# One more PSUM bank for the attention scores, one fewer for the work that shares banks

### Which function is being tuned?

```python
q = rmsnorm(xn @ q_a_w.T, q_a_ln_w) @ q_b_w.T            # 16 heads of 128 + 64 columns
c_kv, k_rope = split(xn @ kv_a_w.T)
kv = rmsnorm(c_kv, kv_a_ln_w) @ kv_b_w.T
q_rope, k_rope = rotate(q_rope), rotate(k_rope)
scores = einsum('bhqd,bhkd->bhqk', q_full, k_full) * SCALING
attn = softmax(where(causal, scores, min))
s = einsum('bhqk,bhkd->bhqd', attn, v).reshape(...) @ o_w.T
return x + s * silu(moe(xn))
```

### What was edited?

The scores get three banks instead of two, the two output banks and the mixing bank move up by one, and the work jobs share two banks instead of three. Counts of semaphores follow.

```diff
-    score_bank, out_bank, mix_bank = bank[0:2], bank[2:4], bank[4]
-    WORK = (5, 6, 7)
+    score_bank, out_bank, mix_bank = bank[0:3], bank[3:5], bank[5]
+    WORK = (6, 7)
...
-                    act.wait_ge(s_scores_free, 2 + u + 1)
+                    act.wait_ge(s_scores_free, 3 + u + 1)
...
-            for free, count in ((s_scores_free, 2), (s_probs, 4), (s_mix_free, 1), (s_out, 2), (s_lo, 4),
+            for free, count in ((s_scores_free, 3), (s_probs, 4), (s_mix_free, 1), (s_out, 2), (s_lo, 4),
...
-                    dve.tensor_tensor_reduce(out=probs[:, h % 2, home(t)], in0=score_bank[s % 2][:, 0:N],
+                    dve.tensor_tensor_reduce(out=probs[:, h % 2, home(t)], in0=score_bank[s % 3][:, 0:N],
...
-                    if s < 2:
+                    if s < 3:
...
-                        ins = pe.matmul(score_bank[s % 2][:, 0:P], qt_f[:, g % 2, j, :], keyt_f[:, b % 2, :],
+                        ins = pe.matmul(score_bank[s % 3][:, 0:P], qt_f[:, g % 2, j, :], keyt_f[:, b % 2, :],
...
-                        ins = three(score_bank[s % 2][:, 0:N], qt_h[:, g % 2, j, rows], qt_l[:, g % 2, j, rows],
+                        ins = three(score_bank[s % 3][:, 0:N], qt_h[:, g % 2, j, rows], qt_l[:, g % 2, j, rows],
```

### What did one profiled run look like?

The page is one execution under the profiler, slowest core; times in us unless marked ns, Lnnn a source line. Parts: engine busy times, 40 slices in busy tenths (PEclk is TensorE's granted clock), DMA queues, the critical chain, the costliest instruction groups (busy, mean ns, idle before and its releaser), DMA issues.

```text
span 1000.6 us, 26278 instructions
## 1 busy us (share of the span) xinstructions
PE 955.4 (95%) x9099; PEld 855.5 (86%) x9099; DVE 858.9 (86%) x2316; ACT 777.1 (78%) x2209; POOL 555.5 (56%) x745
## 2 busy tenths in 40 slices
PE   5999999996999999999999999999999999999986
PEld 4888888895788899898989888988899898889875
DVE  5978787755689989998899999899989989999995
ACT  3544455433899889998999899899989988998883
POOL 3324243212787469648945975696489559844400
PEclk9999999996999999999999999999999999999999
DMA  9676666502267867896787687768867786877783
GB/s 309 205 225 192 199 192 183 155 22 74 46 114 137 165 132 133 144 179 110 144 146 162 111 157 162 141 127 151 164 123 143 146 162 113 152 127 141 143 154 82
DMA packets 400531, 146.82 MB, mean 147 GB/s; under 512 B 342672, under 2 KB 394256, under 8 KB 400400
## 3 DMA queue, kind: packets, MB, share of 16 engines
q1 hardware_dynamic: 399488, 144.75, 68.3%
q10 hardware_dynamic: 912, 0.39, 0.1%
HBM read 45.75 MB, written 16.78 MB: 62 GB/s over the span
## 4 chain that ended last, share of the span: by engine, by line
PE 64%; DVE 7%; issue 3%; ACT 2%; POOL 1%; POOLq 0%; DVEq 0%
PE bank L1097 22%; PE bank L1129 14%; PE bank L1201 10%; PE bank L1184 8%; PE bank L1135 5%; PE bank L1165 2%; DVE probs L1046 2%; DVE split L1077 2%; PE bank L1145 2%; ACT probs L982 1%; DVE mt_l L1019 0%; PE bank L1115 0%; DVE neg_max L1046 0%; DVE mixed L1063 0%; ACT q_tok L958 0%
## 5 line engine op out<-in xcount | busy, mean ns | idle before, releaser
L982 ACT ACTIVATE probs<-probs,neg_max 128x128 f32<-128x128 f32 (+3 forms) x512 | 292.8, 572 | 21.3 <-DVE neg_max L1046 19.0
L1046 DVE CUSTOM_DVE_ANT_0 probs<-bank,mask 128x128 f32<-128x128 f32 (+3 forms) x512 | 248.4, 486 | 60.1 <-PE bank L1097 50.5
L1077 DVE SCALAR_TENSOR_TENSOR split<-probs,split 128x768 f16<-128x768 f32 x252 | 249.0, 988 | 0.0
L801 POOL TENSOR_TENSOR q_turn<-q_tok,cos 128x256 f32<-128x256 f32 x124 | 113.4, 915 | 175.6 <-ACT q_tok L958 160.0
L991 ACT ACTIVATE split<-probs 128x768 f16<-128x768 f32 x252 | 187.6, 744 | 0.0
L1097 PE MATMUL bank<-keyt_h,qt_h 128*128 128x256 f32 (+2 forms) x384 | 146.6, 382 | 11.9 <-DVE neg_max L1046 8.7
L807 POOL TENSOR_TENSOR q_tok<-q_turn 128x256 f32<-128x256 f32 x124 | 129.7, 1046 | 9.7
L1201 PE MATMUL bank<-lat,turned 128*128 128x64 f16 x3840 | 134.2, 193 | 0.7 <-issue 0.6
L1097 PE MATMUL bank<-keyt_h,qt_l 128*128 128x256 f32 (+2 forms) x384 | 129.6, 337 | 0.0
L1097 PE MATMUL bank<-keyt_l,qt_h 128*128 128x256 f32 (+2 forms) x384 | 129.1, 336 | 0.0
L457 ACT ACTIVATE gelu<-bank,b1t 128x512 f32<-128x512 f32 x64 | 44.1, 689 | 108.0 <-PE bank L628 108.0
(11 more groups left out here) (136 smaller groups left out, 2469.9 us busy)
## 6 DMA issues: line engine op xcount, KB each, us to landing
w_in<-in_L_ffn_w SPq DMA_DIRECT2D x16, 1024.0 KB, 7.5
xs<-xt_scratch SPq DMA_DIRECT2D x28, 256.0 KB, 3.2
x_in<-in_L_attn_hidden_states SPq DMA_DIRECT2D x8, 512.0 KB, 5.1
xt_scratch<-xt_h SPq DMA_DIRECT2D x8, 512.0 KB, 5.5
xt_scratch<-xt_l SPq DMA_DIRECT2D x8, 512.0 KB, 6.4
z_scratch<-z SPq DMA_DIRECT2D x16, 256.0 KB, 3.7
gate<-z_scratch SPq DMA_DIRECT2D x16, 256.0 KB, 3.3
aside<-in_L_attn_hidden_states SPq DMA_DIRECT2D x16, 256.0 KB, 3.3
```

Of the source, the lines that this page charges most:

```text
L801: engine.tensor_tensor(q_turn[:, 0], tok, cos[:, t, :].unsqueeze(1).to_broadcast([P, GH, ROPE]), ALU.mult)
L982: act.activation(span, span, ACT.Exp, scale=-1.0, bias=neg_max[:, t:t + 1], accum_out=sums[:, h % 2, t:t + 1]).then_inc(s_probs, 1)
L1046: dve.tensor_tensor_reduce(out=probs[:, h % 2, home(t)], in0=score_bank[s % 2][:, 0:N], in1=mask[:, SEQ - N:SEQ], scale=-SCALE, scalar=-NE ...
L1077: dve.scalar_tensor_tensor(split[:, h % 2, 1, cols], probs[:, h % 2, cols], P_SCALE, split[:, h % 2, 0, cols], ALU.mult, ALU.subtract).the ...
```

### How fast was the old version?

| | before |
|---|---|
| median of 3 runs | 1001.4 us |
| profiled execution | 1002.41 us |
| its span | 1000.6 us |
| PE busy | 955.4 us (95%) |
| DVE busy | 858.9 us (86%) |
| ACT busy | 777.1 us (78%) |
| mean granted clock | 0.991 |

### What was expected?

TensorE was taken to bound the attention stage, with VectorE close behind. A flip cost of 13 us less 7 us kept gain made it 6 us slower, 1007 us, 8 times in 10 between 992 and 1018 us.

### What happened to the run time?

The edit cost 0.8% of the run time.

The kernel after took 1009.0 us, the median of 4 runs (1008.24 to 1010.71), against 1001.4 us of the kernel before on the same chip: a ratio of 1.008, with a 95% interval of 1.0065 to 1.0095. It is slower by 7.7 us.

A forecast was written before the change was run, and what follows sets the result against it.

The forecast's parts named there:

- The gain has a ceiling in the score waits: TensorE's score-bank waits, 300 to 950 us: a third score bank can give back at most 21.6 us there.
- Little of it is kept with two work banks: In the heads, the query job waits for VectorE instead; more room at heads without turning of mixed values keeps 7 us.
- The flips lose a bank: At steps 21, 29 and 37 of seven sequences, flip and query job start later: 0.6 us, 21 times, 13 us.
- The other side: Over long latent and projection stretches, TensorE's lead returns 18 us against 6 us flip cost: 989 us; chance of faster 0.28.

### Why was the prediction right?

The forecast was 1007 us, 992 to 1018, slower with 0.60; measured were 1009.0 us. Step by step:

- **The gain has a ceiling in the score waits.** The forecast summed 16.9 us of weight-load waits and 4.7 us of matmul waits, between 300 and 950 us, to 21.6 us. With three score and three work banks (the output projection squeezed into one bank) the kernel took 987.8 us against 1001.9: 14.1 us. That kernel adds tiles 0 and 2, and 1 and 3, of the projection and so does not compute the reference's output; the shared output bank by itself left the time at 1002.9 us. The ceiling held but was set too high. The two sums show partly the same stalls: at 658.89 us of the kernel before (rows below this list) a weight load had 0.39 and its matmul 0.18 us of one and the same wait. The 16.9 us alone would have been the better bound.
- **Little of it is kept with two work banks.** The forecast said 7 us, since the query job takes over the bank of the turned queries, which VectorE leaves right behind the reduction that the scores used to wait for. Measured: 5.4 us, the difference between the full change and the kernel with two score and two work banks (1014.4 us), good to about 1 us, as the kernel before differed by 0.5 us between the two comparisons. The new wait is the one forecast, though most of the old ones stood one score earlier than the forecast put them: 10.4 us in 22 waits ahead of score 4k+1, 4.2 us in 26 ahead of score 4k+2. In the kernel after, the query job waited 14.5 us in 32 waits for that subtraction, a wait that the kernel before did not have; and with the subtraction put ahead of the reduction in VectorE's order, on top of flips made one step later, the time fell from 1000.0 to 991.6 us (the same order was not tried with two score banks). Where the gain was kept was not forecast as it came: of the 6.0 us between the spans of the kernels with two and with three score banks (two work banks in both), each of the six sequences with flips brought 93.87 - 93.54 = 0.33 us and the last stretch, without flips, 85.82 - 84.15 = 1.67 us.
- **The flips lose a bank.** The forecast read 0.65 us for the flip and 0.19 us for the query job behind it, 21 times, less what a later wait absorbs: 13 us. Over the whole kernel after, the profile has 12.9 us in 21 waits (0.61 us each) and 4.0 us in 21 waits (0.19 us each). In time the lost work bank alone cost 12.5 us at two score banks, where the flips' and the following query jobs' waits are the only new ones in the heads. Making the first three flips of a sequence one step later, behind the query job, took 9.1 us off the full change (1009.0 to 1000.0 us) and cost 1.8 us in the kernel before. The total agrees, but not flip by flip, and to that extent the 13 us are luck: the longest wait, 1.02 us at the first flip of a sequence, came with a loss of 0.1 us, and the two waits of 0.43 us with losses of 0.85 and 0.64 us, beside slower work of VectorE that the forecast did not have (shown below).
- **The other side.** The strongest way to a faster kernel was that the lead of a third bank runs through and brings 18 us, against a flip cost of half the forecast's. The lead did not run through: 5.4 us of 14.1 were kept.

```profile
658.89 0.19 PEld L1097 LDWEIGHTS bank<-keyt_h,qt_h 128*128 128x128 f32 x1 [0.39 <-DVE neg_max L1046]
658.89 0.39 PE L1097 MATMUL bank<-keyt_h,qt_h 128*128 128x256 f32 x1 [0.18 <-DVE neg_max L1046]
```

The total was missed by 2 us. Most of that is the kept gain, the one term that was mis-sized: 7 us forecast, 5.4 measured. The cost of the work bank was 13 us forecast and 12.5 measured.

The main cause of the 7.7 us is the work bank that was given away. It is wanted by three jobs that follow each other within two steps (turned mixed values, flip, query), so that TensorE waits 21 times for VectorE's subtraction at a flip. Taken away alone, it costs 12.5 us; with the flips moved off that cluster the changed kernel takes 1000.0 us, slightly less than before. What kept the third score bank from its full 14 us is in part the same bank count, at the query job.

How a flip's wait becomes lost time stays open. VectorE's split of the probabilities (L1077) took 1030 ns on average after and 988 before, 259.5 - 249.0 = 10.5 us in all, and went back to 986 ns when the flips were moved. In the fifth sequence of the kernel before, the reductions of steps 20, 28 and 36, with the splits that follow the second flip and GpSimd's product beside them, are:

```profile
653.58 0.29 DVE L1046 CUSTOM_DVE_ANT_0 probs<-bank,mask 128x128 f32<-128x128 f32 x1
...
665.86 0.29 DVE L1046 CUSTOM_DVE_ANT_0 probs<-bank,mask 128x128 f32<-128x128 f32 x1
...
669.11 0.95 DVE L1077 SCALAR_TENSOR_TENSOR split<-probs,split 128x768 f16<-128x768 f32 x1
669.19 1.47 POOL L807 TENSOR_TENSOR q_tok<-q_turn 128x256 f32<-128x256 f32 x1
...
670.68 0.66 DVE L1077 SCALAR_TENSOR_TENSOR split<-probs,split 128x512 f16<-128x512 f32 x1
...
677.41 0.29 DVE L1046 CUSTOM_DVE_ANT_0 probs<-bank,mask 128x128 f32<-128x128 f32 x1
```

and in the kernel after, where the reduction of step 20 begins at 657.29:

```profile
669.67 0.29 DVE L1046 CUSTOM_DVE_ANT_0 probs<-bank,mask 128x128 f32<-128x128 f32 x1
...
673.00 0.74 POOL L807 TENSOR_TENSOR q_tok<-q_turn 128x256 f32<-128x256 f32 x1
...
673.24 1.32 DVE L1077 SCALAR_TENSOR_TENSOR split<-probs,split 128x768 f16<-128x768 f32 x1
...
675.12 0.74 POOL L802 TENSOR_TENSOR q_turn<-q_tok,sin 128x256 f32<-128x256 f32 x1
675.18 1.23 DVE L1077 SCALAR_TENSOR_TENSOR split<-probs,split 128x512 f16<-128x512 f32 x1
...
682.07 0.29 DVE L1046 CUSTOM_DVE_ANT_0 probs<-bank,mask 128x128 f32<-128x128 f32 x1
```

The eight steps around the first flip took 12.28 us before and 12.38 after, 0.10 us more. Those around the second took 11.55 and 12.40, 0.85 us more, and in them two splits are slower by 0.37 + 0.57 = 0.94 us: the shifted times let GpSimd begin ahead of the split where it had begun just behind it, or only after it. The third flip is like the second (0.64 us more, the same two splits slower by 0.94 us), and with the work bank alone taken away the three losses are 0.11, 0.84 and 0.63 us. So most of the loss stands where splits got slower, and not where TensorE waited longest. No run removes the slower splits and keeps the waits, so how much of the 9.1 us each is worth is not shown.

### What carries over to other kernels?

Moving a buffer from one ring to another is priced by two lists: the waits of the ring that grows, which are the ceiling of the gain, and for each job of the ring that shrinks, the end of the read-out that now stands ahead of it, set beside the job's start in the timeline. Where a producer and a consumer are tied at several places, a freed wait can reappear at the next tie; the next tie here was released half a microsecond behind the first. And a short new wait is not its own price: here it also shifted which instructions of two other engines met. Before a buffer is taken away, look at the densest cluster of jobs in the schedule: moving three jobs by one step and one read-out ahead of an unrelated reduction was worth 17.5 us (1009.0 to 991.6 us), more than twice the loss from the change.

### What did the runs show that was not expected?

The same split (L1077) of 512 columns takes three quite different times: 0.66, 1.2 and, six times, 1.8 us. The timeline of the kernel before:

```profile
680.74 1.55 POOL L807 TENSOR_TENSOR q_tok<-q_turn 128x256 f32<-128x256 f32 x1
680.74 0.95 DVE L1077 SCALAR_TENSOR_TENSOR split<-probs,split 128x768 f16<-128x768 f32 x1
...
682.30 0.66 DVE L1077 SCALAR_TENSOR_TENSOR split<-probs,split 128x512 f16<-128x512 f32 x1
...
684.34 0.73 POOL L807 TENSOR_TENSOR q_tok<-q_turn 128x256 f32<-128x256 f32 x1
...
688.04 0.74 POOL L802 TENSOR_TENSOR q_turn<-q_tok,sin 128x256 f32<-128x256 f32 x1
688.11 1.22 DVE L1077 SCALAR_TENSOR_TENSOR split<-probs,split 128x512 f16<-128x512 f32 x1
```

At 682.30 it took 0.66 us; GpSimd was at rest when it began. At 688.11 it took 1.22 us, with a GpSimd product (L802) begun 0.07 us earlier that ran until 688.78: the 0.66 us of the split, counted back from its end at 689.33, begin at 688.67, so it stood about 0.56 us, until GpSimd was nearly done. It goes the other way too: at 680.74 GpSimd's addition took 1.55 us beside a split of 0.95 us, where the next one, at 684.34 with no split beside it, took 0.73 us. Of the 126 splits of 512 columns 63 took 1.2 us before, and 62 of these had an L802 running when they began; after there were 76 of them and with three score and three work banks only 48, all with an L802 running. The mean of all splits was 954 ns at 987.8 us, 1030 ns at 1009.0 us. The Trainium skill says why in "SBUF — State Buffer", section "Who interferes with whom": a VectorE instruction with two SBUF inputs and a GpSimd instruction that reads SBUF share one read interface, and the second to issue is blocked until the first is done. The split has two SBUF inputs (probs and split), and the trace agrees with the rule in both directions: the split that began second stood 0.56 us, and GpSimd's addition that ran beside a split took 1.55 us instead of 0.73. So a change of who waits where also changes which instructions collide, by up to 19 us of VectorE's busy time between these arrangements (240.4 against 259.5 us).

With three score banks TensorE also reaches the mixing (L1201) ahead of its transposed probabilities: 4.9 us in 6 waits after and 6.9 us in 12 waits with three and three banks, 1.0 us in 2 waits before. Of the 6 after, 5 are in the last sequence. The rows name no engine as releaser. The view of the transposing DMA (L871) has a median of 3.4 us to landing in both kernels; that the mixing waited for it was not tested.
